# Two transformer layers on eight cores: another order in the first, and another choice and scatter in the second

**Trace summary.** One profiled execution on the slowest core, in us unless ns is written; L12 is line 12 of the kernel. 1 busy time (PEld: TensorE's weight loads), 2 busy tenths in 40 slices (PEclk: granted clock), 3 DMA queues, 4 the chain that ended last, 5 costly groups with the idle time before them and its releaser, 6 DMA issues.

```text
span 214.5 us, 4358 instructions; the slowest of 8 cores (212.5 to 214.5 us)
## 1 busy us (share of the span) xinstructions
PE 195.2 (91%) x1715; PEld 129.9 (61%) x1715; DVE 147.0 (69%) x271; ACT 134.0 (62%) x294; POOL 43.9 (20%) x53
## 2 busy tenths in 40 slices
PE   6688999989999999999999999986899978999994
PEld 6565665454564654646646466763555556899983
DVE  1567887596684966949597757798999959533321
ACT  2277967648496584865958571647789873564540
POOL 4080031000010000100101010822639759000000
PEclk9999999999999999999999999999999999999998
DMA  6999800000000000000000000000590003342001
GB/s 131 276 302 314 295 22 5 0 2 3 0 0 3 0 3 0 0 5 0 3 0 5 0 0 5 0 0 0 99 290 8 3 0 92 139 117 54 0 5 49
DMA packets 6245, 11.95 MB, mean 56 GB/s; under 512 B 832, under 2 KB 1344, under 8 KB 6224
## 3 DMA queue, kind: packets, MB, share of 16 engines
q1 hardware_dynamic: 6224, 11.66, 18.6%
HBM read 11.36 MB, written 0.29 MB: 54 GB/s over the span
## 4 chain that ended last, share of the span: by engine, by line
PE 48%; DVE 35%; issue 6%; ACT 4%; DMA 4%; SPq 0%; DVEq 0%; ACTq 0%
PE PS L387 11%; DVE NMAX L647 6%; DVE LEFT L1245 6%; DVE TOP L1246 5%; PE PS L362 5%; PE PS L346 5%; DMA WRAW<-w_qkv 4%; DVE PT L653 4%; PE PS L1009 3%; PE PS L1021 3%; PE PS L1037 3%; DVE QK L70 2%; PE PS L373 2%; DVE G L1280 2%; PE PS L503 2%
## 5 line engine op out<-in xcount | busy, mean ns | idle before, releaser
L544 ACT ACTIVATE PR<-PS,NMAX 128x512 f32<-128x512 f32 x64 | 43.4, 685 | 33.0 <-DVE NMAX L647 33.0
L647 DVE TENSOR_REDUCE NMAX<-PS 128x2 f32<-128x1024 f32 x32 | 38.9, 1219 | 0.6 <-PE PS L346 0.2
L653 DVE COPY PT<-PS 128x512 f32<-128x512 f32 x32 | 21.9, 684 | 14.8 <-PE PS L362 14.8
L362 PEld LDWEIGHTS PS<-ident,PR 64*128 64x128 f32 x512 | 18.6, 138 | 20.8 <-issue 19.6
L346 PE MATMUL PS<-QK 64*128 64x512 f32 x192 | 30.1, 418 | 0.6 <-DVE QK L70 0.6
L387 PE MATMUL PS<-PT,V 128*64 128x512 f32 x112 | 29.8, 615 | 0.4 <-DVE X L736 0.3
L1375 POOL TENSOR_TENSOR A<-A,causal 128x512 f32<-128x512 f32 x16 | 24.0, 1523 | 18.3 <-ACT A L1145 18.3
L362 PE MATMUL PS<-ident,PR 64*128 64x64 f32 x512 | 22.7, 228 | 1.3 <-ACT PT L552 1.2
L313 POOL TENSOR_SCALAR RB<-RINV 128x512 f32<-128x512 f32 x8 | 4.9, 618 | 91.5 <-DVE RINV L661 91.5
L1145 ACT ACTIVATE A<-PS 128x768 f32<-128x768 f32 (+2 forms) x16 | 19.0, 1234 | 3.8 <-PE PS L928 3.5
L552 ACT ACTIVATE PT<-PS 128x512 f32<-128x512 f32 x32 | 19.2, 599 | 1.3 <-PE PS L362 1.3
(11 more groups left out here) (225 smaller groups left out, 341.8 us busy)
## 6 DMA issues: line engine op xcount, KB each, us to landing
W1F<-w SPq DMA_DIRECT2D x8, 256.0 KB, 10.5
W2F<-w SPq DMA_DIRECT2D x8, 256.0 KB, 10.6
GT<-gate_scratch SPq DMA_DIRECT2D x8, 256.0 KB, 6.6
POS<-place_scratch SPq DMA_DIRECT2D x8, 256.0 KB, 3.8
WRAW<-w_qkv SPq DMA_DIRECT2D x3, 512.0 KB, 8.1
WO<-w_o SPq DMA_DIRECT2D x1, 512.0 KB, 9.7
X<-x SPq DMA_DIRECT2D x1, 256.0 KB, 3.5
RAW<-w_qk SPq DMA_DIRECT2D x1, 256.0 KB, 9.7
```

The lines of the kernel that those rows point to most:

```text
L362: last = nc.tensor.transpose(PS[:, 4 + r, a:a + DH], PR[rows, c % 2, s, cols(t)], ident[rows, rows])
L544: last = nc.scalar.activation(PR[:, c % 2, s, :], PS[:, 2 * (c % 2) + s, :], ACT.Exp, bias=NMAX[:, c % 2, s:s + 1], accum_out=RSUM[:, c // ...
L647: nc.vector.tensor_reduce(NMAX[:, c % 2, :], PS[:, b:b + 2, :], AX.X, ALU.max, negate=True).then_inc(max_ready, 1)
L653: nc.vector.tensor_copy(turned_half(n, i, 0), PS[:, 4, :].rearrange("p (k q) -> p k q", q=DH)).then_inc(ta_copied, 1)
```

**Starting point.**

| | before |
|---|---|
| median of 3 runs | 216.31 us (216.01 to 217.04) |
| profiled execution, its own time | 216.18 us |
| span of its slowest core | 214.5 us (others from 212.5) |
| busy: TensorE, VectorE, ScalarE, GpSimd | 195.2, 147.0, 134.0, 43.9 us |
| chain that ended last, by engine | PE 48%, DVE 35%, issue 6%, ACT 4%, DMA 4% |

**Computes.**

```python
def reference(...):
    x = L0_attn_x
    xn = _layernorm(x, axis=-1)
    x = x + _L0_attn_ref(xn, L0_attn_kernel, L0_attn_WO) + _L0_ffn_ref(xn, ...)
    xn = _layernorm(x, axis=-1)
    return x + _L1_attn_ref(xn, ...) + _L1_ffn_ref(xn, ...)

def _L1_ffn_ref(x, router_w, w1, b1, w2, b2):
    capacity = max(1, int(Sz * CAP_FACTOR / E) + 1)
    scores = jax.nn.softmax(jnp.einsum('bsd,ed->bse', x, router_w), axis=-1)
    gate_vals, sel_idx = jax.lax.top_k(jnp.swapaxes(scores, 1, 2), capacity)
    tokens = x[b_idx, sel_idx]
    h = jnp.einsum('becd,edh->bech', tokens, w1) + b1[None, :, None, :]
    h = jax.nn.gelu(h, approximate=False)
    y = jnp.einsum('bech,ehd->becd', h, w2) + b2[None, :, None, :]
    return jnp.zeros_like(x).at[b_idx, sel_idx].add(y * gate_vals[..., None])
```

**Change tried.** In layer 0 the first 256 columns of the query and key weights are loaded ahead of the value weights, and the others after them. ScalarE stages the first projections before the shifted copy, and the copies of the values are shared between ScalarE and VectorE. From the second pair on, the key projection of pair n+2 stands before the output projection and uses PSUM bank 6, and the outputs of the pair before move behind the next scores.

In layer 1 the normalization goes by groups of heads instead of tiles. The scores of an expert are split in two halves of 256 columns on separate partitions; 17 rounds sort both at once, and a merge of the two sorted lists gives the limit of the choice. Marks above and equal to the limit are counted, and the places are written both to SBUF and to PSUM; the one-hot matrices read them from PSUM. The rows of the first six experts are scaled by their gates and split in a high and a low part, and two matrix products with a selection matrix of GpSimd add them up with features on the partitions; that sum is turned back once and added to the residual. The product with the output weights of the attention moves behind the last expert.

```diff
         def sync(sp):
             sp.dma_start(X[:], x).then_inc(x_in, 16)
-            sp.dma_start(WRAW[:, 0, :], w_qkv[0]).then_inc(q_in, 16)
-            sp.dma_start(WRAW[:, 1, :], w_qkv[1]).then_inc(k_in, 16)
+            sp.dma_start(WRAW[:, 0, FIRST], w_qkv[0][:, FIRST]).then_inc(first_q_in, 16)
+            sp.dma_start(WRAW[:, 1, FIRST], w_qkv[1][:, FIRST]).then_inc(first_k_in, 16)
             sp.dma_start(WRAW[:, 2, :], w_qkv[2]).then_inc(v_in, 16)
             sp.dma_start(CONST[:], smalls).then_inc(small_in, 16)
+            sp.dma_start(WRAW[:, 0, LATER], w_qkv[0][:, LATER]).then_inc(q_in, 16)
+            sp.dma_start(WRAW[:, 1, LATER], w_qkv[1][:, LATER]).then_inc(k_in, 16)
             sp.dma_start(WRKV[:], w_rkv).then_inc(rkv_in, 16)
...
             pool.wait_ge(v_in, 16)
             nc.gpsimd.tensor_scalar(WVH[:], WRAW[:, 2, :], 1.0, 1.0, ALU.mult, ALU.mult).then_inc(wv_high, 1)
-            nc.gpsimd.tensor_scalar(WQH[:, LATER], WRAW[:, 0, LATER], SCALE, 1.0, ALU.mult, ALU.mult)
-            nc.gpsimd.tensor_scalar(WKH[:, LATER], WRAW[:, 1, LATER], 1.0, 1.0, ALU.mult, ALU.mult).then_inc(rest_high, 1)
             pool.wait_ge(wv_high, 1)
             nc.gpsimd.tensor_tensor(WVL[:], WRAW[:, 2, :], WVH[:].bitcast(F32), ALU.subtract).then_inc(wv_low, 1)
+            pool.wait_ge(q_in, 16)
+            nc.gpsimd.tensor_scalar(WQH[:, LATER], WRAW[:, 0, LATER], SCALE, 1.0, ALU.mult, ALU.mult)
+            pool.wait_ge(k_in, 16)
+            nc.gpsimd.tensor_scalar(WKH[:, LATER], WRAW[:, 1, LATER], 1.0, 1.0, ALU.mult, ALU.mult).then_inc(rest_high, 1)
...
             for n in range(1, PAIRS):
                 c = TILES * n
                 scores(n, 0)
                 if n >= 2:
+                    if n + 2 < PAIRS:
+                        pe.wait_ge(o_scaled, n - 1)
+                        project((WKH, WKL), n + 2, 6, k_ready)
                     project_out(n - 2)
...
-                outputs(n - 1, 0)
+                if n == 1:
+                    outputs(0, 0)
                 turn(c)
                 scores(n, 2)
+                if n > 1:
+                    outputs(n - 1, 0)
                 outputs(n - 1, 1)
-                if n + 2 < PAIRS:
-                    pe.wait_ge(q_split, n + 3)
-                    project((WKH, WKL), n + 2, 7, k_ready)
-                outputs(n - 1, 2)
+                if n == 1:
+                    outputs(0, 2)
+                    pe.wait_ge(q_split, 4)
+                    project((WKH, WKL), 3, 7, k_ready)
                 turn(c + 1)
                 scores(n, 3)
+                if n > 1:
+                    outputs(n - 1, 2)
                 outputs(n - 1, 3)
...
             nc.scalar.activation(WARM[:, 2:3], WARM[:, 0:1], ACT.Exp)
+            stage_high(0, 0, 4)
+            stage_high(0, 1, 5)
             act.wait_ge(xl_ready, 1)
             act.wait_ge(cleared, 2)
             nc.scalar.activation(XP[:, 1:S + 1], PS[:, 0, :], ACT.Copy).then_inc(xp_ready, 1)
...
             def copy_values(v):
                 act.wait_ge(v_ready, v + 1)
                 nc.scalar.activation(V[:, v // 2, (v % 2) * 512:(v % 2) * 512 + 512], PS[:, 6 + v % 2, :],
-                                     ACT.Copy).then_inc(v_copied, 1)
-
-            stage_high(0, 0, 4)
-            stage_high(0, 1, 5)
+                                     ACT.Copy).then_inc((even_copied, odd_copied)[v % 2], 1)
+
             stage_high(1, 0, 6)
             stage_high(1, 1, 7)
+            copy_values(0)
             exps(0)
-            copy_values(0)
-            copy_values(1)
             copy_values(2)
...
+                if 2 <= n < PAIRS - 2:
+                    stage_high(n + 2, 1, 6)
...
             row_max(0)
             row_max(1)
 
+            copy_values(1)
             dve.wait_ge(xp_ready, 1)
             dve.wait_ge(small_in, 16)
             chain(nc.vector.tensor_tensor(XD[:], XP[:, 1:S + 1], XP[:, 0:S], ALU.subtract))
+            copy_values(3)
+            copy_turned(0)
             for k in range(2):
                 last = nc.vector.scalar_tensor_tensor(XR[:, k, :], XD[:], CONST[:, MU0 + k:MU0 + k + 1], XP[:, 0:S],
                                                       ALU.mult, ALU.add)
             last.then_inc(mixed, 1)
...
-                if n + 2 < PAIRS:
-                    stage_low(n + 2, 0, 7)
+                if n == 1:
+                    stage_low(3, 0, 7)
+                elif n + 2 < PAIRS:
+                    stage_low(n + 2, 1, 6)
...
+                if 2 <= n < PAIRS - 2:
+                    stage_low(n + 2, 0, 7)
                 copy_turned(c + 1)
-                if n + 2 < PAIRS:
-                    stage_low(n + 2, 1, 7)
+                if n == 1:
+                    stage_low(3, 1, 7)
                 row_max(c + 3)
...
+    ROUNDS = (min(CAPACITY, S // 2) + 7) // 8
+    TURNED_EXPERTS = 6
...
+        LEFT = sb("LEFT", [SLOT + E, S // 2])
+        TOPS = sb("TOPS", [SLOT + E, ROUNDS, 8])
+        SECOND = sb("SECOND", [E, ROUNDS, 8])
+        TURNED = sb("TURNED", [E, ROUNDS, 8])
+        BOTH = sb("BOTH", [E, CAPACITY + 1])
+        LIMIT = sb("LIMIT", [E, 1])
+        OVER = sb("OVER", [E, S])
+        FREE = sb("FREE", [P, E])
+        RANK = sb("RANK", [P, TILES, E])
+        KEPT = PS[:, 5, P:P + TILES * E].rearrange("p (t e) -> p t e", e=E)
+        PLACE = PS[:, 5, P + TILES * E:P + 2 * TILES * E].rearrange("p (t e) -> p t e", e=E)
...
             def count_marks():
 
                 pe.wait_ge(consts1, 1)
                 pe.wait_ge(sel_ready, 1)
-                marks = SELR[:].rearrange("p t e -> p (t e)")
+                marks = SELR[:].rearrange("p t k e -> p (t k e)")
+                wide, end = 2 * E, 2 * E * TILES
+                for t in range(TILES):
+                    nc.tensor.matmul(PS[:, 5, end:end + E], CR[:, 1, :], SELR[:, t, 0, :], start=(t == 0),
+                                     stop=False, skip_group_check=True)
                 for k in range(1, TILES):
-                    nc.tensor.matmul(PS[:, 5, k * E:TILES * E], CR[:, 1, :], marks[:, 0:(TILES - k) * E], start=(k == 1),
+                    nc.tensor.matmul(PS[:, 5, k * wide:end], CR[:, 1, :], marks[:, 0:end - k * wide], start=False,
                                      stop=False, skip_group_check=True)
-                nc.tensor.matmul(PS[:, 5, 0:TILES * E], CR[:, 0, :], marks, start=False, stop=True,
+                nc.tensor.matmul(PS[:, 5, 0:end], CR[:, 0, :], marks, start=False, stop=True,
                                  skip_group_check=True).then_inc(cum_ready, 1)
...
+            def scatter_turned(e):
+
+                if e == 0:
+                    pe.wait_ge(divided, GROUPS)
+                pe.wait_ge(ys_copied, e + 1)
+                pe.wait_ge(one_ready, e + 1)
+                for part in range(2):
+                    last = nc.tensor.matmul(PS[:, 5, :], YSP[:, e % 2, part, :], ONE[:, e % GO_RING, :],
+                                            start=(e == 0 and part == 0), stop=(e == TURNED_EXPERTS - 1 and part == 1))
+                last.then_inc(scattered, 1)
+
             def scatter(e):
-                if e == 0:
-                    pe.wait_ge(xt_copied, 3)
+                if e == TURNED_EXPERTS:
+                    pe.wait_ge(yt_copied, 1)
                 pe.wait_ge(ys_copied, e + 1)
                 pe.wait_ge(go_ready, e + 1)
                 for t in range(TILES):
                     last = nc.tensor.matmul(PS[:, 7, cols(t)], GO[:, e % GO_RING, cols(t)], YS[:, e % 2, :],
-                                            start=(e == 0 and t == 0), stop=False, skip_group_check=True)
+                                            start=(e == TURNED_EXPERTS and t == 0), stop=False, skip_group_check=True)
...
+            for m in range(2):
+                nc.tensor.transpose(PS[0:SLOT + E, 4, cols(m)], SPLIT[:, m, :, :].rearrange("p h s -> p (h s)")[:, 0:SLOT + E],
+                                    ident[:])
+            for m in range(2):
+                last = nc.tensor.transpose(PS[0:E, 4, cols(2 + m)], SPLIT[:, m, 1, 0:E], ident[:])
             last.then_inc(sc_turned, 1)
             for g in range(GROUPS):
                 k = PER_GROUP * g
                 scores(k)
+                if g == GROUPS - 1:
+                    count_marks()
...
-                    turn_outputs(0)
+                    turn_marks()
+            gather(0)
+            gather(1)
             turn_places()
-            gather(0)
-            turn_outputs(1)
-            gather(1)
             outputs(GROUPS - 1, 0)
             outputs(GROUPS - 1, 1)
+            turn_outputs(0)
             hidden(0)
+            turn_outputs(1)
+            outputs(GROUPS - 1, 2)
             turn_outputs(2)
-            outputs(GROUPS - 1, 2)
             outputs(GROUPS - 1, 3)
             gather(2)
...
                     pe.wait_ge(divided, GROUPS)
+                    pe.wait_ge(xt_copied, 3)
```

(231 more changed lines are left out.)

84 lines of the change are left out of this document (35 added, 49 removed).

**Estimate beforehand.** Bounds: normalization at the start, TensorE in the layer-0 pairs and experts, the fourth group's scores and squares before the gather. Sum: 2.0 + 1.6 + 3.0 + 2.2 = 8.8 us, from 216.3 to 207.5 us; range 203.5 to 211.5.

**Outcome.** Run time went down by 3.5%.

| | before | after |
|---|---|---|
| ratio of the times, after to before | | 0.9651 (95% interval 0.9599 to 0.9703) |
| span of a core, median over executions | 213.2 us | 205.9 us |
| end of layer 0 (the normalized tokens are turned), core 0 | 132.70 us | 127.81 us |
| first row of the result is added, core 0 | 210.01 us | 202.52 us |

The kernel became 3.5% faster: 216.2 us, the median time of the kernel before beside it, times the ratio is 208.6 us. In most executions of the changed kernel two to four cores show a granted clock of 0.86 and take 222 us or more, which makes its plain median 224.69 us; the ratio, the spans and all readings here are of executions and cores at a granted clock of 0.985 or above.

What follows compares the result with a forecast made beforehand.

Steps and rivals of the forecast that it cites:

- The order of the pairs: Layer-0 pairs: TensorE nearly full, another order only fills the 0.69 us gap per turn; about 0.4 us in four pairs, 1.6 us.
- The start: Start of layer 0: 256 query and key columns first, normalization sets the pace, projections staged before the shifted copy; 2.0 us less.
- The choice: Layer 1: 33 half-length steps about 16 us instead of 25.5, about 4.5 given back, fourth group's scores and squares pace; 3.0 us.
- The experts: Layer 1, TensorE the chain: six turned scatters save 2.3 us, turning the sum costs 0.5, moved output-weight product saves 0.4; 2.2 us.
- The rival: Short steps keep most cost, choice ends later, row copies and selection matrices pace the experts: about 219 us; chance of slower 0.04.

**Why the total was right and its parts were not.**

The forecast was 207.5 us with 203.5 to 211.5 as its range. The direction and the sum held: the ratio of 0.9651 makes 208.6 us of 216.2. But the sum gave layer 0 the smaller part, 3.6 of 8.8 us, and layer 1 the larger, 5.2 us. It was the other way round. With the old layer 0 put back a core took 210.55 us instead of 205.9, with the old layer 1 put back 208.45 us, and the kernel before takes 213.2: layer 0 gave 4.65 us and layer 1 2.55 us. So 1.05 us too little was forecast for the one and 2.65 us too much for the other; that the total still came close is in part luck.

**The order of the pairs, the largest single cause, was under-sized: 1.6 us forecast, 2.8 us measured** when that order alone was put back. The step that failed is the reading that TensorE is nearly full, so that another order only fills the gap of 0.69 us at the turn of a pair. That gap is a piece of the chain on VectorE; TensorE's own idle rows were 0.30 us there and 0.17 us in the rest of the pair. The turn still gave 0.48 us, near the 0.4 of the forecast: the output projection with the wait behind it took 0.98 us instead of 1.46. What the step left out is that the order also changes how long the same products take. The sixteen output products of a pair now stand in two runs of eight and take 3.74 us, where four runs of four took 4.05. These 0.31 us lay in TensorE's busy time (13.01 of 13.48 us before, 12.48 of 12.70 after) and in no idle row. A pair takes 0.78 us less in all; four pairs make 3.1 us by the trace and 2.8 by the run. The run puts both effects back together, so their shares are read from the rows, and why two runs of four take longer than one of eight was not tried.

**The start** was forecast at 2.0 us: columns loaded early free the first projection from the key weights, and normalization sets the pace instead. On core 0 the first scores came 1.3 us earlier (13.44 to 12.11), on core 6, whose loads had been late, 2.6 us; the rows of the forecast were those of the one core that the loads delayed most. The mechanism held in part. On core 6 the key weights are staged at 5.39 us instead of 9.88, but on core 1 of the same execution at 10.17, and its first scores came at 14.55. And on core 6 normalization doesn't set the pace alone: its tokens are complete at 7.16 us, while TensorE is still at filler products that keep it busy, and the copy of the turned tokens begins 0.91 us later, against 0.43 on core 0. What is left of layer 0 beyond the pairs, 4.65 - 2.8 = 1.85 us, holds the start and the sharing of the value copies, which no run separated.

**The choice** was forecast by its parts: half-length steps of about 16 us, and 4.5 us given back by the merge, the count of ties and the placing, with the scores of the fourth group as the new limit, which leaves 3.0 us. The sort took 15.9 us, and the gather began 2.6 us earlier although the choice ended 6.0 us earlier. The chain of waits left VectorE's choice and stays on TensorE's work for the groups (scores, outputs, turnings) from 146.88 us to the gather at 167.91; the wait of the marks for TensorE (1.3 us) and the counting and placing (until 5.2 us after the choice) lie beside it. So this step held up to the gather. What it missed lies behind: the first hidden product was 3.1 us ahead, the first expert's output only 1.1 us. Of the four turnings of the attention's outputs two stood ahead of the first hidden product before, and now one does; the other three stand behind it, in one PSUM bank, and each waits for the division of the group before. The stretch between the two marks took 4.70 us before and 6.65 after. With the turnings in two banks it took 5.33 us, and a core was 0.85 us faster, as part of the gain was lost again at the first expert's own turning. So most of the loss is shown to be these waits; the 0.63 us that remain are about the length of the one turning more (0.60 us), which is read from the rows and was not tried.

**The experts** were forecast at 2.2 us net: six scatters of 0.5 us instead of 0.89, less 0.5 us for turning the sum, plus 0.4 us for the product with the output weights, moved into the final wait. Measured from the first expert's output to the end, they gave 1.5 us. The term that was too large is the scatter. A turned one holds the chain 0.66 us: 0.56 us for its two products of 512 columns, and 0.10 us by which they start later, right behind the split of the rows in a high and a low part on VectorE. The six take 3.80 us instead of 5.34, which saves 1.54 us and not 2.3. Turning the sum took 0.44 us, and the wait of 0.34 us ahead of the last products is gone, as forecast. With no expert turned a core took 207.7 us, 1.8 us more, of which 0.7 us is a wait that only that kernel has; the other 1.1 us are the 1.54 less 0.44.

**The rival**, in which short steps keep most of their cost and the time is 219 us, didn't come about: the eight largest of 256 columns take 0.42 us against 0.68 of 512, as the 0.43 and 0.69 us of VectorE's other steps had said.

**The operand in PSUM** had no term in the sum. With the places read from SBUF the one-hot matrices took 6.86 us instead of 4.62 and a core 206.4 us instead of 205.9: the gather of the first matrix begins just as early, and what reaches the chain is a wait of 0.42 us, of TensorE's turning of the places for the last matrix. The Trainium skill, in "GPSIMD Engine Reference", section "Specifications", says that GpSimd shares its SBUF interfaces with VectorE and that VectorE's instructions with two SBUF inputs contend for them; by that rule the trace agrees, since GpSimd's masks beside the matrices took 1.91 us with two SBUF inputs on VectorE and 1.26 us with one of them in PSUM.

**What to carry to other kernels.**

A busy share near one says that an engine is seldom idle by the record, not that its work can't be done in less: here the same output products took 0.31 us less a pair in longer runs. The chain alone doesn't size it either: other engines held some 6 us of it in an old pair and 1.5 us in a new one, and the pair became 0.78 us shorter. Lay out the rows of the full engine for one period, from each group's start to the next, and ask which groups a new order joins or parts and which waits it fills. Where one step of a long chain gets shorter, follow its lead from stage to stage to the end; here 6.0 us became 2.6 at the gather and 1.1 at the first expert. Size a term for the start of a kernel on a core whose loads are typical, not on the slowest one.

**What the runs showed of the hardware.**

GpSimd's selection matrices, a comparison of 128x512 values with a column, took longer than its multiplication of the same size. What the trace of the changed kernel's core 6 says of them (duration in ns: lowest, median, highest):

```profile
L1491 POOL TENSOR_SCALAR ONE<-POS,SLOT x6: 1995/2000/2081, 178.0 to 189.3; 128x512 fp32r<-128x512 f32 x6
```

and the group of multiplications on the page of the kernel before (busy us, mean ns, idle before):

```profile
L313 POOL TENSOR_SCALAR RB<-RINV 128x512 f32<-128x512 f32 x8 | 4.9, 618 | 91.5 <-DVE RINV L661 91.5
```

2.00 us against 0.62 for the same number of values. The Trainium skill, in "GPSIMD Engine Reference", section "Engine selection", calls GpSimd's elementwise additions, multiplications and maxima with one input roughly line-rate; the multiplication at 1.2 ns a column agrees. The comparison took 3.9 ns a column. Its rounded output (fp32r) is not what makes it slow: a multiplication of 128x512 with such an output took 0.62 us too (line 1478 of the changed kernel). Whether it is the comparison or the column operand was not tried; it costs nothing here, since the trace shows no engine that waited for these matrices.
